# Cross-attention softmax maxima in five uneven units, with the steps 6.5 fills behind

### Which function is being tuned?

```python
q = (x @ Wq + bq)     # 16 heads of 8
k = (ctx @ Wk + bk)   # 512 keys
v = (ctx @ Wv + bv)
attn = softmax(einsum('bhqd,bhkd->bhqk', q, k) / sqrt(8))   # 16 x 256 x 512 per batch element
out = einsum('bhqk,bhkd->bhqd', attn, v)
x = x + tail(out)     # c0: out @ Wo + bo;  c1: relu(out @ W1 + b1) @ W2 + b2
```

### Which lines change?

Units of 4, 4, 4, 4 heads (8 fills each) become units of 3, 4, 4, 3, 2 heads (6, 8, 8, 6, 4 fills) in both cross attentions. Step 0 has the key 12.5 in place of 15.3, the first step of a later unit comes 6.5 fills behind that unit's last fill, and steps within a unit have a distance of 1.55 in place of 2. The seven identity products ahead of step 0 are left out there, and every early fill is followed by one identity product; before, fills 8 to 14 had two. The causal attention a0 keeps its order.

```diff
-    c.units = 4 if c.has_max else 0
-    c.unit_heads = c.heads // 4
-    c.unit_cols = c.unit_heads * TILES
-    c.unit_steps = c.steps // 4
-    c.unit_fills = 6 if kind == "causal" else 8
-    c.fills = 4 * c.unit_fills if c.has_max else 0
-    c.lead = 6 if kind == "causal" else 7
+    c.unit_heads = dict(causal=(8, 8, 8, 8), cross=(3, 4, 4, 3, 2), hyper=())[kind]
+    c.units = len(c.unit_heads)
+    c.head_of = [sum(c.unit_heads[:u]) for u in range(c.units + 1)]
+    c.fill_of = [h * 3 // 4 if kind == "causal" else h * TILES for h in c.head_of]
+    c.step_of = [h // c.hps for h in c.head_of]
+    c.fills = c.fill_of[-1] if c.has_max else 0
+    c.lead = 6 if kind == "causal" else 6.5
...
-    c.warm = 7
+    c.warm = 7 if kind == "causal" else 0
...
-    u, i = divmod(t, c.unit_steps)
-    return c.unit_fills * (u + 1) + c.lead + c.unit_fills * i / c.unit_steps + 0.3
+    if c.kind == "causal":
+        return c.fill_of[1] + c.lead + 1.5 * t + 0.3
+
+    key = 0.0
+    for i in range(t + 1):
+        u = max(u for u in range(c.units) if c.step_of[u] <= i)
+        key = max(c.fill_of[u + 1] + c.lead, key + 1.55)
+    return key
...
-    at += [(c.unit_fills * (u + 1) + c.turn_at, ("max_turn", u)) for u in range(c.units)]
+    at += [(c.fill_of[u + 1] + c.turn_at, ("max_turn", u)) for u in range(c.units)]
...
-                        if i < c.unit_fills + c.lead:
-
-                            keep_warm(6, 1 if k == "a0" else 2 if i >= c.unit_fills else 1)
+                        if i < c.fill_of[1] + c.lead:
+
+                            keep_warm(6, 1)
...
-                        if c.has_max and i % c.unit_steps == 0:
-                            pe.wait_ge(row[i // c.unit_steps], 16 * (r + 1 + c.before["maxed"]))
+                        if i in row:
+                            pe.wait_ge(row[i], 16 * (r + 1 + c.before["maxed"]))
```

More of the change, by code:

```diff
@@ L139, in dve_order @@
     at = [(float(f), ("max", f)) for f in range(c.fills)]
-    at += [(c.unit_fills * (u + 1) - 0.5, ("split", u)) for u in range(c.units if not c.pool_splits else 0)]
-    at += [(c.unit_fills * (u + 1) + c.turn_at + c.turn_lag, ("rows", u)) for u in range(c.units)]
+    at += [(c.fill_of[u + 1] - 0.5, ("split", u)) for u in range(c.units if not c.pool_splits else 0)]
+    at += [(c.fill_of[u + 1] + c.turn_at + c.turn_lag, ("rows", u)) for u in range(c.units)]
     _, turns = product_steps(c)
@@ L210, in build_program @@
         m_rest = sb("m_rest", [P, 2, 16])
-        m_rows = sb("m_rows", [STACK, 4, P], BF16)
+        m_rows = sb("m_rows", [STACK, 5, P], BF16)
         bn = sb("bn", [P, TILES, 6])
@@ L292, in build_program @@
         ATT_MAX = " s_mm s_max m_split m_tp m_ev row0 row1 row2 row3"
-        late_att = sems("late", ATT + ATT_MAX)
+        late_att = sems("late", ATT + ATT_MAX + " row4")
         att = dict(a0=sems("a0", ATT + KV + ATT_MAX + " order order_late o_add"), **{k: late_att | sems(k, KV) for k in ("c0", "a1", "c1")})
@@ L334, in split_max @@
         def split_max(eng, op, A, c, u, count):
-            n = c.unit_cols
-            src, pt, left = mx[:, u * n:(u + 1) * n], m_parts[:, u % 2, 0:NPART * n].rearrange("p (a n) -> p a n", n=n), m_rest[:, u % 2, 0:n]
+            n, first = c.unit_heads[u] * TILES, c.head_of[u] * TILES
+            src, pt, left = mx[:, first:first + n], m_parts[:, u % 2, 0:NPART * n].rearrange("p (a n) -> p a n", n=n), m_rest[:, u % 2, 0:n]
             op.tensor_copy(pt[:, 0, :], src).then_inc(A["m_split"], 1)
@@ L474, in attention_pe @@
                 f0, t0, g0, u0 = counts(k, r)
-                row = [A[f"row{u}"] for u in range(4)] if c.has_max else []
+                row = {c.step_of[u]: A[f"row{u}"] for u in range(c.units)}
                 if k == "a0":
@@ L499, in attention_pe @@
                         max_turned += 1
-                        n = c.unit_cols
+                        n = c.unit_heads[i] * TILES
                         nc.tensor.matmul(bank(7)[0:NPART * n, S:S + P], m_parts[:, i % 2, 0:NPART * n], identb[:, :],
@@ L1038, in attention_dve @@
                         take_max(k, i).then_inc(A["s_max"], 1)
-                        if (i + 1) % c.unit_fills == 0 and not c.pool_splits:
+                        if i + 1 in c.fill_of and not c.pool_splits:
                             dve.wait_ge(A["s_max"], f0 + i + 1)
@@ L1353, in split_maxima @@
                 for u in range(c.units):
-                    pool.wait_ge(A["s_max"], f0 + c.unit_fills * (u + 1))
+                    pool.wait_ge(A["s_max"], f0 + c.fill_of[u + 1])
                     if u0 + u >= 2:
@@ L1442, in max_rows @@
                     sp.wait_ge(A["m_ev"], counts(k, r)[3] + u + 1)
-                    w = c.unit_heads * S
-                    sp.dma_start(q_stack[k][STACK:ROWS, u * w:(u + 1) * w], m_rows[0:NPART * c.unit_cols, u, :])\
+                    n = c.unit_heads[u]
+                    sp.dma_start(q_stack[k][STACK:ROWS, c.head_of[u] * S:c.head_of[u + 1] * S], m_rows[0:NPART * n * TILES, u, :])\
                         .then_inc(A[f"row{u}"], 16)
```

### What does the profiler show before the change?

One profiled execution on the slowest core, in us unless ns is written; L12 is line 12 of the kernel. 1 busy time (PEld: TensorE's weight loads), 2 busy tenths in 40 slices (PEclk: granted clock), 3 DMA queues, 4 the chain that ended last, 5 costly groups with the idle time before them and its releaser, 6 DMA issues.

```text
span 274.4 us, 3520 instructions; the slowest of 8 cores (267.0 to 274.4 us)
## 1 busy us (share of the span) xinstructions
PE 192.0 (70%) x1356; PEld 104.3 (38%) x1356; DVE 127.7 (47%) x339; ACT 116.8 (43%) x152; POOL 53.7 (20%) x74
## 2 busy tenths in 40 slices
PE   0368499972964969999845429939603979999655
PEld 0234254751632832444324316424201314444334
DVE  0297168671472269784113436301174168870122
ACT  0369540640643020378644337009552100778361
POOL 7345001601940065115005000012000002110000
PEclk9999959996896699999985758988955999999989
DMA  6229300795390120000000000726300300000000
GB/s 157 73 81 115 34 7 18 120 118 192 94 254 11 51 37 0 3 2 3 5 10 0 0 0 1 136 36 136 38 0 0 87 1 1 1 3 2 2 0 19
DMA packets 9964, 12.69 MB, mean 46 GB/s; under 512 B 3796, under 2 KB 7828, under 8 KB 9604
## 3 DMA queue, kind: packets, MB, share of 16 engines
q1 hardware_dynamic: 6372, 7.68, 13.4%
q0 software_dynamic: 976, 4.20, 7.8%
q10 hardware_dynamic: 2592, 0.52, 1.1%
HBM read 10.03 MB, written 2.26 MB: 45 GB/s over the span
## 4 chain that ended last, share of the span: by engine, by line
PE 47%; DVE 20%; DMA 16%; ACT 9%; issue 5%; SPq 2%; DVEq 0%; ACTq 0%
PE ps L468 9%; PE ps L359 6%; PE ps L404 6%; PE ps L430 4%; DMA qs<-m_rows 4%; DMA stage<-parts_k_a 4%; DVE mx L999 3%; DMA x_res<-x_all 3%; DMA qs<-parts_k_a 3%; SPq L1408 2%; ACT probs L808 2%; PE ps L532 2%; PE ps L621 2%; PE ps L567 2%; PE ps L573 2%
## 5 line engine op out<-in xcount | busy, mean ns | idle before, releaser
L808 ACT ACTIVATE probs<-ps 128x1024 f32<-128x1024 f32 (+1 forms) x48 | 45.5, 953 | 65.2 <-PE ps L430 39.1
L359 PE MATMUL ps<-mask_qk,identb 128*128 128x512 bf16 x207 | 55.8, 392 | 3.3 <-issue 3.3
L999 DVE TENSOR_REDUCE mx<-ps 128x1 f32<-128x512 f32 x64 | 40.5, 683 | 15.3 <-PE ps L404 15.3
L367 PE MATMUL ps<-wa,xn 128*128 128x128 f32 x12 | 3.9, 425 | 37.3 <-DVE xn L942 28.8
L359 PEld LDWEIGHTS ps<-mask_qk,identb 128*128 128x128 bf16 x207 | 20.8, 101 | 23.4 <-issue 5.1
L404 PE MATMUL ps<-ks_c,qc 128*128 128x512 bf16 x64 | 23.3, 385 | 6.0 <-DMA qc<-parts_q_c 2.3
L1015 DVE RECIPROCAL rden<-ps 128x8 f32<-128x8 f32 x20 | 4.1, 205 | 46.0 <-PE ps L532 45.9
L430 PE MATMUL ps<-qc,ks_c 128*128 128x256 bf16 x128 | 19.4, 274 | 0.1
L468 PE MATMUL ps<-probs,v_c 128*32 128x256 f32 x256 | 19.2, 389 | 0.0
L367 PEld LDWEIGHTS ps<-wa,xn 128*128 128x128 f32 x12 | 1.6, 193 | 38.5 <-DVE xn L942 18.8
L338 POOL CAST m_parts<-mx 128x8 bf16<-128x8 f32 x8 | 1.5, 190 | 70.1 <-DVE mx L999 43.0
(11 more groups left out here) (244 smaller groups left out, 343.0 us busy)
## 6 DMA issues: line engine op xcount, KB each, us to landing
stage<-ctx_all SPq DMA_DIRECT2D x1, 1344.0 KB, 12.8
ks_c<-parts_k_c POOLq DMA_DIRECT2D x4, 256.0 KB, 5.8
stage<-x_all SPq DMA_DIRECT2D x1, 1024.0 KB, 8.3
parts_k_c<-parts_ck POOLq DMA_DIRECT2D x2, 384.0 KB, 3.1
f2w<-w_f POOLq DMA_DIRECT2D x1, 576.0 KB, 13.5
ks_c<-parts_k_c POOLq DMA_DIRECT2D x4, 128.0 KB, 8.2
f1w<-w_f POOLq DMA_DIRECT2D x1, 512.0 KB, 10.0
wa<-w_a ACTq DMA_DIRECT2D x1, 384.0 KB, 6.6
```

Source lines behind the costliest of these rows:

```text
L359: nc.tensor.matmul(bank(b), identb[:, :], mask_qk[:, :, :].rearrange("p a b -> p (a b)"), start=True, stop=True)
L367: last = nc.tensor.transpose(bank(7)[:, j * P:(j + 1) * P], xn[:, j, :], ident)
L808: nc.scalar.activation(o[:, :, 0:n], slot[:, :, 0:n], ACT.Exp, scale=SCALE, bias=eps_col[:, 2:3] if c.kind == "hyper" else 0.0).then_inc(A ...
L999: return nc.vector.tensor_reduce(mx[:, f:f + 1], src, AX.X, ALU.max, negate=True)
```

### What were the times without the change?

| what | before |
| --- | --- |
| time, median of 3 runs | 276.74 us |
| time of the profiled execution | 276.24 us |
| its span on the slowest core | 274.4 us (cores 267.0 to 274.4) |
| TensorE matmul busy | 192.0 us (70%), 1356 instructions |
| VectorE busy | 127.7 us (47%), 339 |
| ScalarE busy | 116.8 us (43%), 152 |
| GpSimd busy | 53.7 us (20%), 74 |
| maxima of the cross attentions (L999), 64 | 40.5 us, 683 ns each |
| fills (L404), 64 | 23.3 us, 385 ns each |
| step scores (L430), 128 | 19.4 us, 274 ns each |

### What was expected?

VectorE's maxima pace a cross attention up to step 0, TensorE from step 4 on; step 4 comes 1.2 us earlier in each of two cross attentions, 2.4 us in all, giving 274.3 us, range 272.2 to 276.9.

### Faster or slower?

Slower: a run takes 1.1% more time than it did.

The changed kernel takes 279.49 us (median of 4 runs, 278.72 to 280.95), the kernel before, run beside it, 276.09 us (275.16 to 276.98). The ratio is 1.0107, with a 95% interval of 1.0067 to 1.0147: slower, by about 1%. The ratios leave out slow executions (one die's cores longer at a lower clock, or a time over 1.5% above the kernel's fastest), so they can differ from the ratio of the medians.

A forecast was written before the change was run, and what follows sets the result against it.

The forecast's parts named there:

- Step 0 and its rows: Each cross attention's start: TensorE ready at about 109.8 us, rows delay step 0 to about 110.3, against 113.45 before.
- Step 4: In each cross attention, step 4 at about 117.1 us against 118.31, 1.2 us earlier.
- The same TensorE-bound work behind it: From step 4 on TensorE sets the pace, work unchanged apart from one fill, turn and row copy; 1.2 us gained per attention.
- The clock as the way to the other side: Five thin fills ahead of step 3 lower the clock lastingly: about 3 us lost per attention, near 280 us; slower overall 0.11.

The follow-up runs named there:

- the repeat: The changed kernel once more, nothing edited, against the kernel before: 277.88 us beside 277.20 us, ratio 1.002 (0.998 to 1.006).

### Why was the prediction wrong?

It said 274.3 us, 2.4 us faster; the kernel was 3.4 us slower in the first comparison and 0.7 us slower in the repeat. The change starts the attentions' steps (scores of one head with the maximum already taken off) earlier, by smaller first units of fills (the scores from which VectorE takes the maxima) and by leaving out identity products whose results nobody reads.

**Step 0 and its rows: right in the result.** The prediction put step 0 about 3.1 us earlier, with a wait of 0.5 us for its rows. In the first attention of the slowest core it came 3.24 us earlier, at 8.04 us from the first fill in place of 11.28 us, with a wait of 0.6 us on the row transfer; in a second attention that ran at clock 1.00 all through (called undisturbed below) it came 3.15 us earlier and waited 0.2 us. One sum inside doesn't come out: three fills (1.8 us) and the identity products (1.5 us) less than 113.45 make TensorE ready at 110.15, where the prediction has 109.8. The start of the step hangs on the rows' arrival, which was worked out apart, so this didn't spoil it.

**Step 4: right, and undersized.** It put step 4 1.2 us earlier. In an undisturbed second attention it came at 14.58 us from the first fill in place of 16.29 us, 1.7 us earlier.

**"The same TensorE-bound work behind it": this step failed.** The prediction took the part from step 4 on as work that TensorE does back to back, so that a lead at step 4 is kept to the end. The part is as short as TensorE's work only if no item of its list, taken strictly in order, stands in front of something unfinished. The new order puts several there. The lead was 1.7 us at step 4, 0.6 us at step 8 and gone at step 11, and the second attention took 37.54 us in place of 37.42 us. The main cause of the measured outcome is this: units of 3, 4, 4, 3, 2 heads with their new step order cost 2.0 us in a cross attention, as much as leaving out the identity products gives (1.85 us), so the two halves of the change cancel. With only the identity products taken out of the kernel before, the second attention took 35.57 us and the kernel 273.32 us beside 277.15 us, ratio 0.987; with the identity products put back into the changed kernel it took 39.33 us and the kernel 280.74 us, ratio 1.0145. The 2.0 us are waits of TensorE, read in the two kernels without the products: on VectorE's maxima 1.4 us against 0.7 us, on the row transfers 0.5 us against none, behind a normalisation in the shared bank 0.3 us against none, on exponentials 0.2 us against none, on ScalarE's copies of finished products (its evacuations) 1.6 us against 1.3 us. The prediction had looked for such waits up to step 4 and not behind it.

**Which knob costs the 2.0 us: no single one.** Without the identity products an undisturbed attention took 35.57 us with the old units and spacing, 37.8 us with five units and evenly spaced steps, and 37.8 us with four units and the new spacing. Either half costs about as much as both; the wait moved, to 0.9 us on GpSimd's split of the fifth unit's maxima in the one and to 1.2 us on the transfer of the last unit's rows in the other.

**The clock as the way to the other side: partly.** The prediction feared that the five fills ahead of step 3, which stand alone, would lower the granted clock, at 3 us for each attention. The clock fell right behind them in 2 of 32 attentions of the changed kernel's two traces, at 1.3 us where it was measured; in the others it didn't fall there. The 280 us that the prediction gave for this case lie close to the measured 279.5 us, but by coincidence: that way didn't make the time. Putting the identity products back didn't repair the time but made it longer, so the clock within the attentions is not the main cause. Another fall, at the first fills of an attention, cost about 1.0 us where it came. It came in 4 of 40 attentions with the identity products and in 20 of 56 without them; whether leaving them out has a part in that stays open.

**The rest of the 3.4 us.** The attentions themselves add about 0.1 us each at clock 1.00. The mean over the cores has 1.2 us less ahead of the first attention, 0.6 us more in it, 1.9 us more between the attentions, 0.7 us in the second one and 0.6 us behind it, and these go with low clock: between the attentions it lasted 39.0 us against 35.7 us before (37.4 us in the second trace, where the stretch was 0.9 us longer than before), the beginning of the second attention ran at clock 0.54 on the slowest core against 1.00 before, and the last stretch at 0.77 against 0.89. The code between and behind is untouched. In the trace of the second comparison no core had the low clock in the second attention, and the ratio was 1.002 (0.998 to 1.006). The Trainium skill's page "TensorE: Matmul & The Clock Gate" says in its Part 1 (section "What's actually happening") that one kernel has 6, 11 or 14 matmuls at the low clock, depending on the clock gate's phase at the kernel's start; the two traces of the changed kernel agree in that the same program differs from run to run, with 4 of 8 and 0 of 8 cores low at the beginning of the second attention. The kernel before, too, differs between comparisons: its medians were 276.09 us in the first and 277.15, 277.98 and 277.20 us in the later ones, so the first may have caught it at its fast end. The two intervals, 1.0067 to 1.0147 and 0.998 to 1.006, don't meet, so how much of the 1% belongs to the change stays open; what is shown is that the change gives no gain, and why.

### What carries over to other kernels?

An earlier start of a stage is worth only what is left of it at the stage's end: go through the engine's in-order list to the end and set each item against the time at which its input is ready, above all where several producers share two buffers or where a 4 us chain (maximum, split, turn, copy, 2 us transfer) closes a unit of fills. When a change joins two edits, cost each alone; here the identity products, which only fill time, cost 1.9 us in an attention and the new units with their order cost 2.0 us, and only a run with one edit at a time showed a gain of 1.3% hidden in a change that gained nothing. A time of eight cores that differs by one per cent also needs the granted clock of the untouched stretches, and a second comparison, before it is explained.

### What did the runs show of the hardware that was not expected?

Leaving out seven back-to-back identity products and seven of the 22 others in each cross attention, and nothing else, did no harm that the time shows: the kernel got 1.3% faster, though its clock, averaged over cores and runs, was 0.880 against 0.885 before. The stretch behind the second attention took 15.6 to 16.0 us or 16.9 to 17.3 us and nothing between, by whether the clock was low in it for 3.4 us or for 6.8 us and more; 7 of 8 cores had the short form in the kernel before, whose second attention takes 37.42 us, none with only the products taken out (35.57 us), and none with them put back into the changed kernel (39.33 us). So a shorter stage can come with up to 1.4 us more in the next one through the clock, and a longer one can too. When the clock fell at the first fills of an attention, they came 0.43 us apart with their identity products (223.66, 224.08, 224.51 us on core 7 of the changed kernel) in place of 0.22 us, and step 0 came 1.0 us later; this happened in 1 to 9 of the 16 cross attentions of a trace, ahead of every instruction of the attention that differs between the kernels.
